# Filling the pipeline of a fused token mixer: an own order of work for each engine ahead of the first slot

**Profiler page.** How to read it: one execution, slowest core, us unless ns; L and a number is a source line. 1 busy time by engine, 2 the same in 40 slices (tenths; PEclk the granted TensorE clock), 3 DMA queues, 4 the chain that set the end, 5 groups by cost and what they waited for, 6 DMA issues and landing times.

```text
span 892.2 us, 14198 instructions
## 1 busy us (share of the span) xinstructions
PE 854.4 (96%) x4108; PEld 425.7 (48%) x4172; DVE 824.0 (92%) x1261; ACT 713.2 (80%) x1171; POOL 684.2 (77%) x654
## 2 busy tenths in 40 slices
PE   2689999999999999999999999999999999999997
PEld 2334444545454444545454454445454454545443
DVE  5999999999999999999999999999999999998862
ACT  4458888888888888888888888888888888888862
POOL 1257878888787878887787878778787877888775
PEclk9689999999999999999999999999999999999999
DMA  9113334333333333333333333333333333331221
GB/s 304 44 36 95 101 100 97 102 111 95 103 100 106 100 94 112 94 105 96 105 100 99 107 100 105 95 100 100 106 100 106 100 98 99 100 104 54 71 66 54
DMA packets 110215, 88.38 MB, mean 99 GB/s; under 512 B 75376, under 2 KB 75376, under 8 KB 110192
## 3 DMA queue, kind: packets, MB, share of 16 engines
q1 hardware_dynamic: 110192, 88.12, 34.4%
HBM read 37.75 MB, written 33.55 MB: 80 GB/s over the span
## 4 chain that ended last, share of the span: by engine, by line
PE 88%; POOL 1%; issue 1%; DVE 0%; ACT 0%; POOLq 0%; ACTq 0%
PE VO_ps L315 12%; PE VO_ps L316 12%; PE R_ps L316 12%; PE R_ps L315 12%; PE VO_ps L314 12%; PE R_ps L314 12%; PE F_ps L325 11%; PE XT L352 6%; POOL gate L717 0%; POOL gate L713 0%; POOL x_sb L727 0%; DVE gate L627 0%; ACT gate L461 0%; POOLq L56 0%; ACT xn L418 0%
## 5 line engine op out<-in xcount | busy, mean ns | idle before, releaser
L713 POOL TENSOR_TENSOR gate<-gate 128x512 f32<-128x512 f32 x128 | 162.8, 1272 | 132.2 <-ACT gate L461 132.2
L314 PE MATMUL VO_ps<-wvo_hi,v_hi 128*128 128x512 f16 x512 | 194.1, 379 | 0.3 <-DVE gate L641 0.3
L314 PE MATMUL R_ps<-wr_hi,r_hi 128*128 128x512 f16 x512 | 194.0, 379 | 0.0
L315 PE MATMUL R_ps<-wr_lo,r_hi 128*128 128x512 f16 x512 | 194.0, 379 | 0.0
L316 PE MATMUL R_ps<-wr_hi,r_lo 128*128 128x512 f16 x512 | 194.0, 379 | 0.0
L315 PE MATMUL VO_ps<-wvo_lo,v_hi 128*128 128x512 f16 x512 | 194.0, 379 | 0.0
L316 PE MATMUL VO_ps<-wvo_hi,v_lo 128*128 128x512 f16 x512 | 194.0, 379 | 0.0
L574 DVE TENSOR_TENSOR_SCAN state<-decay,state,XT 128x512 f32<-128x512 f32 x128 | 162.9, 1273 | 20.5 <-ACT W L400 18.0
L717 POOL TENSOR_TENSOR gate<-gate 128x512 f32<-128x512 f32 x127 | 161.8, 1274 | 18.2
L727 POOL TENSOR_TENSOR x_sb<-x_sb,gate 128x512 f32<-128x512 f32 x127 | 161.7, 1273 | 0.3
L721 POOL TENSOR_TENSOR r_lo<-r,r_hi 128x512 f16<-128x512 f32 x128 | 149.1, 1165 | 16.4 <-ACT r_hi L405 16.4
(11 more groups left out here) (117 smaller groups left out, 1210.8 us busy)
## 6 DMA issues: line engine op xcount, KB each, us to landing
x_sb<-in_L_attn_x_dram SPq DMA_DIRECT2D x128, 256.0 KB, 2.7
out_dram<-x_sb SPq DMA_DIRECT2D x128, 256.0 KB, 2.3
yT<-y SPq DMA_TRANSPOSE x128, 2.5
gate<-in_L_attn_Wr_dram SPq DMA_DIRECT2D x1, 1024.0 KB, 7.8
gate<-in_L_attn_Wo_dram SPq DMA_DIRECT2D x1, 1024.0 KB, 8.8
wv_in<-in_L_attn_Wv_dram SPq DMA_DIRECT2D x1, 1024.0 KB, 11.1
rhs_in<-in_L_ffn_rhs_dram SPq DMA_DIRECT2D x1, 1024.0 KB, 12.3
mix<-n_L_attn_time_mix_v_dram SPq DMA_DIRECT2D x1, 2.0 KB, 3.6
```

What stands on the lines that cost most here:

```text
L314: pe.matmul(bank[:, :], hi[:, g, c, cols], w_hi[:, c, :], start=(c == 0), stop=False)
L315: pe.matmul(bank[:, :], hi[:, g, c, cols], w_lo[:, c, :], start=False, stop=False)
L713: pool.tensor_tensor(sf[:, r % 2, :], sf[:, r % 2, :], f1[:, r % 2, :], ALU.mult).then_inc(silu_done, 1)
```

**Old kernel.**

| what | before |
|---|---|
| median of 3 runs | 893.51 us (893.27 to 895.25) |
| the profiled execution | 893.99 us |
| its span in the profile | 892.2 us |
| PE busy | 854.4 us (96%) |
| DVE busy | 824.0 us (92%) |
| ACT busy | 713.2 us (80%) |
| POOL busy | 684.2 us (77%) |
| PE, share of the chain that ended last | 88% |

**Reference program.**

```python
# x: (8, 2048, 512) f32; all weights 512 x 512 f32; mix and decay vectors have 512 values
def attn(x, time_decay, mix_v, mix_r, Wv, Wr, Wo):
    d = jnp.exp(-jnp.exp(time_decay))
    prev[t] = x[t - 1] + prev[t - 1] * d          # a scan along the sequence
    v_in = x * mix_v + prev * (1.0 - mix_v)
    r_in = x * mix_r + prev * (1.0 - mix_r)
    v = v_in @ Wv.T
    return sigmoid(r_in @ Wr.T) * (v @ Wo.T)

def ffn(x, rhs):                                  # int8 product
    lhs_scale = max(absmax(x, row), 1e-12) / 127
    rhs_scale = max(absmax(rhs, column), 1e-12) / 127
    return (round(x / lhs_scale) @ round(rhs / rhs_scale)) * lhs_scale * rhs_scale

xn = layernorm(x)
out = x + attn(xn, ...) * silu(ffn(xn, rhs))
```

**Modification.** The slots -13 to -2 are replaced by a `fill()` of each engine, a straight list of the same pieces in an order of its own; the pipelined slots begin at -1. The mix and decay vectors are loaded as 12 rows and turned by PE. The largest magnitudes of Wr and Wo are replaced by the sums of magnitudes along each partition's rows, taken by ACT; the maxima over the partitions are taken by turning a broadcast of the four columns on PE and reducing on DVE; the two chains of scales become one. rhs is turned by PE, and its column maxima are four reductions. All four chunks of rhs are scaled on POOL. In the fill, the mixing terms go to PSUM rather than to SBUF. The order of the loads and the PSUM banks change too. Cut to its core (`of(n, ahead)` gives the slot in which tile or chunk n is worked on that far ahead):

```diff
-            for u in range(-LEAD, 1):
-                prepare(u)
+            for u in (-1, 0):
                 slot(u, u)
...
         def _(sp):
+            def fill():
+                for t in range(2):
+                    load_x(t)
+                for k, vector in enumerate((mix_v, mix_r, time_decay)):
+                    sp.dma_start(mixrows[k * HC:(k + 1) * HC, :], vector.rearrange("(c p) -> c p", p=P)).then_inc(mix_loaded, 16)
+                for t in range(2, 8):
+                    load_x(t)
+                load_weight(wo_in, Wo, wo_loaded)
+                load_weight(wv_in, Wv, wv_loaded)
+                load_weight(wr_in, Wr, wr_loaded)
+                load_weight(rhs_in, rhs, rhs_loaded)
+                for t in range(8, 14):
+                    load_x(t)
...
         def _(pe):
+            def fill():
...
+                pe.wait_ge(sums_ready, 2)
+                pe.wait_ge(maxima_ready, 1)
+                spread(Y_ps, wmax).then_inc(bounds_spread, 1)
+                pe.wait_ge(wv_loaded, 16)
+                multiply_wvo(0)
+                pe.wait_ge(wr_ready, 1)
+                turn(wr_in, 2, wr_banks, wr_turned)
+                pe.wait_ge(wr_ready, 2)
+                turn(wr_in, 3, wr_banks, wr_turned)
+                turn_chunk(*of(3, 6))
+                pe.wait_ge(rhs_loaded, 16)
+                pe.wait_ge(wr_ready, 3)
+                turn(rhs_in, 0, rhs_banks, rhs_turned)
...
+                pe.wait_ge(bounds_ready, 1)
+                multiply_wvo(1)
+                pe.wait_ge(colscale_ready, 1)
+                spread(F_ps, colscale)
+                spread(R_ps, colinv).then_inc(scales_spread, 1)
+                pe.wait_ge(wvo_ready, 1)
+                multiply_wvo(2)
+                turn_chunk(*of(4, 6))
+                pe.wait_ge(wvo_ready, 2)
+                multiply_wvo(3)
...
         def _(act):
+            def magnitudes(w, at, loaded, unused):
+                act.wait_ge(loaded, 16)
+                act.activation(unused[:, :, :], w, ACT.Abs, accum_out=wmax[:, at:at + 1]).then_inc(sums_ready, 1)
+            def fill():
+                tables()
+                for t in range(4):
+                    normalise(*of(t, 9))
+                magnitudes(wo_in, 2, wo_loaded, wq)
...
+                magnitudes(wr_in, 1, wr_loaded, qT)
+                normalise(*of(4, 9))
+                mix_x_r(*of(1, 5))
+                mix_x_v(*of(1, 5))
+                upper_wr(0)
...
+                upper_r(*of(2, 5))
+                mix_x_r(*of(3, 5))
+                act.wait_ge(scales_spread, 1)
+                act.copy(rinv[:, :], R_ps[:, :]).then_inc(rinv_ready, 1)
+                mix_x_v(*of(3, 5))
+                upper_wvo(1)
+                scale_rows(*of(2, 4))
+                upper_v(*of(2, 5))
+                upper_wvo(2)
+                upper_r(*of(3, 5))
+                upper_v(*of(3, 5))
+                act.copy(rscale[:, :], F_ps[:, :]).then_inc(rscale_ready, 1)
+                upper_wvo(3)
...
         def _(dve):
+            def weight_scales():
+                dve.wait_ge(bounds_spread, 1)
+                dve.tensor_reduce(wall[:, :], Y_ps[:, :].rearrange("p (k n) -> p k n", n=P), AX_X, ALU.max).then_inc(bounds_ready, 1)
+                dve.wait_ge(bounds_ready, 1)
+                then(dve.tensor_tensor(wall[:, 0:1], wall[:, 0:1], wall[:, 2:3], ALU.mult))
+                then(dve.tensor_scalar(wpow[:, :], wall[:, 0:2], wall[:, 3:4], 1e-30, ALU.mult, ALU.max))
...
+            def column_maximum(c):
+                dve.wait_ge(rhs_turned, c + 1)
+                dve.tensor_reduce(colmax[:, c:c + 1], rhs_banks[c][:, :], AX_X, ALU.max,
+                                  apply_absolute_value=True).then_inc(colmax_done, 1)
...
+            def fill():
...
+                row_maximum(*of(3, 8))
+                dve.wait_ge(wv_loaded, 16)
+                dve.tensor_reduce(wmax[:, 0:1], wv_in[:, :, :].rearrange("p c n -> p (c n)"), AX_X, ALU.max,
+                                  apply_absolute_value=True).then_inc(maxima_ready, 1)
...
+                scan(*of(0, 5))
+                row_scales(*of(3, 8))
+                mix_r_in(*of(0, 5))
+                mix_v_in(*of(0, 5))
+                weight_scales()
+                scan(*of(1, 5))
+                row_sums(*of(8, 13))
+                lower_wr(0)
+                lower_wr(1)
...
+                row_maximum(*of(6, 8))
+                dve.wait_ge(rhs_scaled, HC)
+                dve.tensor_scalar(wq[:, :, :], rhs_in[:, :, :], MAGIC, MAGIC, ALU.add, ALU.subtract).then_inc(wq_ready, 1)
+                lower_wvo(3)
...
         def _(pool):
-                    over_partitions(wall[:, 0:3], wmax[:, 0:3], wr_max, wr_max_all)
-                    over_partitions(wall[:, 3:5], wmax[:, 3:5], wvo_max, wvo_max_all)
+            def fill():
...
+                pool.wait_ge(rinv_ready, 1)
+                scale_columns(0)
+                scale_columns(1)
+                lower_v(*of(2, 5))
+                scale_columns(2)
+                lower_r(*of(3, 5))
+                scale_columns(3)
+                lower_v(*of(3, 5))
+                row_factors(*of(11, 13))
```

More of the change, by code:

```diff
@@ L177, in mixer_kernel, with each_slot @@
         block = ctx.enter_context(nc.Block())
-        LEAD = 13
-        def each_slot(eng, slot, prepare=lambda u: None):
-            for u in range(-LEAD, 1):
-                prepare(u)
+        def each_slot(eng, slot):
+            for u in (-1, 0):
                 slot(u, u)
@@ L192, in each_slot, with of @@
                 slot(u, u)
+        def of(n, ahead):
+            return n - ahead, n - ahead
         def live(u, ahead):
@@ L225, in _, with load_x, load_weight, turn_rows @@
         def _(sp):
[L226 to L235, removed]
+            def load_x(t):
+                sp.dma_start(x_sb[:, t, :], x_rows[bass.ds(t * P, P), :]).then_inc(x_loaded[t], 16)
+            def load_weight(tile, weight, loaded):
+                sp.dma_start(tile[:, :, :], weight.rearrange("(c p) n -> p c n", p=P)).then_inc(loaded, 16)
+            def turn_rows(u, r):
+                wait(sp, y_done, u + 5)
+                wait(sp, q_done, u + 3)
+                sp.dma_start_transpose(yT[:, r % 2, :, :], y[:, r % 2, :]).then_inc(yT_done[r % 2], 16)
+            def fill():
[11 more added lines that the diff above has]
+                    load_x(t)
+                for t in range(3):
+                    turn_rows(*of(t, 4))
             def slot(u, r):
@@ L250, in slot @@
                     sp.dma_start(out_rows[bass.ds(u * P, P), :], x_sb[:, r % RING, :]).then_inc(out_stored[r % RING], 16)
[L252 to L255, removed]
+            fill()
+            for u in range(-1, NT):
                 slot(u, u % SEQ)
@@ L263, in _ @@
             pe.wait_ge(ident_ready, 1)
[L265 to L306, removed]
@@ new lines, in turn, with spread, turn_chunk @@
+            def turn(source, c, banks, turned):
+                for o in range(HC):
+                    last = pe.transpose(banks[c][:, o * P:(o + 1) * P], source[:, o, c * P:(c + 1) * P], ident[:, :])
+                last.then_inc(turned, 1)
+            def spread(bank, values):
+                for c in range(HC):
+                    last = pe.transpose(bank[:, c * P:(c + 1) * P], values[:, c:c + 1].to_broadcast([P, P]), ident[:, :])
+                return last
+            def turn_chunk(u, r):
+                c = (r + 6) % GT
+                g = ((r + 6) // GT) % 2
+                wait(pe, xn_done, u + 6 - c + GT)
+                wait(pe, scan_done, u + 5)
+                for j in range(GT):
+                    last = pe.transpose(XT_ps[r % 2][:, j * P:(j + 1) * P], xn[:, g * GT + j, c * P:(c + 1) * P], ident[:, :])
+                last.then_inc(xT_done, 1)
@@ new lines, in multiply_wvo @@
+            def multiply_wvo(c):
+                for i in range(HC):
+                    last = pe.matmul(wvo_banks[c][:, :], wv_in[:, i, c * P:(c + 1) * P], woT[:, i, :],
+                                     start=(i == 0), stop=(i == HC - 1))
+                last.then_inc(wvo_done, 1)
+            def fill():
+                pe.wait_ge(mix_loaded, 48)
+                pe.transpose(F_ps[:, 0:3 * HC], mixrows[:, :], ident[0:3 * HC, 0:3 * HC]).then_inc(mix_turned, 1)
+                pe.wait_ge(wo_loaded, 16)
+                turn(wo_in, 0, wo_banks, wo_turned)
+                turn(wo_in, 1, wo_banks, wo_turned)
+                turn(wo_in, 2, wo_banks, wo_turned)
+                turn_chunk(*of(0, 6))
+                pe.wait_ge(mix_copied, 1)
+                turn(wo_in, 3, wo_banks, wo_turned)
+                turn_chunk(*of(1, 6))
+                pe.wait_ge(wr_loaded, 16)
+                pe.wait_ge(woT_ready, 2)
+                turn(wr_in, 0, wr_banks, wr_turned)
+                pe.wait_ge(woT_ready, HC)
+                turn(wr_in, 1, wr_banks, wr_turned)
+                turn_chunk(*of(2, 6))
```

(209 more changed lines are left out.)

213 lines of the change are left out of this document (84 added, 129 removed).

**Predicted.** The prediction took DVE, not PE, to limit the fill, with time following the first product's start. 6.9 + 3 - 0.7 - 2 gave about 7 us, so 893.5 falls to 886.5 us, range 883.0 to 891.5 us.

**Outcome.** Change in run time: -1.5%.

| | before | after |
|---|---|---|
| median | 893.39 us (4 runs, 891.71 to 895.25) | 879.24 us (4 runs, 879.03 to 879.38) |
| ratio, 95% interval | 1 | 0.9845 (0.9833 to 0.9856) |
| the profiled execution, its span | 893.99 us, 892.2 us | 879.03 us, 877.2 us |
| first product of a tile | 57.80 us | 44.03 us |
| DVE starts its first pipelined slot | 61.90 us | 47.29 us |

A forecast was written before the change was run, and what follows sets the result against it.

The forecast's parts named there:

- the fill is bound by DVE and the slots behind it do not change: Ahead of the first pipelined slot: DVE busy 9.90 of 10 us between 30 and 40 us; nothing of a slot changes.
- the time moves with the start of the first product: End of the fill: time moves as much as that start, from 57.80 to near 51 us, if DVE's first slot does.
- 6.9 us of long operations: Leaving DVE: maxima of Wr and Wo 4.6 us; strided column maximum 3.7 us for 2.7 us; two rhs scalings 1.3 us.
- 3 us of chain and mixing: On DVE: the merged chain of scales and mixing terms read from PSUM should bring about 3 us more, an estimate.
- a new reduction of 0.7 us: Added on DVE: one more reduction of 512 columns for the maxima over partitions, about 0.7 us against the gain.
- I take 2 us of the gain as lost there: New hand-overs: the one chain of scales waits for ACT's second pass, both weights' halves start behind it; 2 us lost.
- the 7.2 us of the sum: The predicted gain in the fill: 6.9 + 3 - 0.7 - 2, given as about 7 us.
- The way to a slower time: ACT becomes the fill's chain, four weight blocks take 6.12 us each; first product past 60 us, about 896 us; slower 0.08.
- the 2.5 us estimated: ACT's two passes over 2,048 elements: about 2.5 us each, by the cast's 626 ns.

**Why the prediction was wrong in size.**

The main cause of the measured 14.1 us is that DVE, the last engine into the pipelined slots, starts its first one at 47.29 instead of 61.90 us, and the largest part of that is the order of the loads and of DVE's list, which ended the long waits in which DVE stood still in the first 20 us. With the new order and the single chain of scales, but otherwise the old operations, the kernel took 884.10 us, 9.2 us below the 893.31 us of the kernel before beside it, and DVE was idle for 4.41 instead of 11.54 us until its first slot; the other new operations bring the remaining 4.9 us. The chain was not put back by itself. DVE spends 1.24 us on it against 4.12 us on the two chains before, and 1.7 us of those 4.12 us are two small operations that were held up beside POOL in that execution and not in another. So 1.2 to 2.9 us of the 9.2 us may be the chain's, and 6 to 8 us the order's, an estimate from these durations.

- That the fill is bound by DVE and the slots behind it do not change: right. In eight kernels (before, after and six variants) the span is 829.9 to 830.6 us longer than the moment at which DVE starts its first pipelined slot, while that moment moves from 61.90 to 46.67 us.
- That the time moves with the start of the first product, as long as DVE's first slot moves as much: the condition was what mattered. With PE's gap ahead of the last weight block filled in the kernel before, that block took 3.68 instead of 6.12 us, and in the profiled execution the first product began 4.9 us earlier, but the median was only 0.6 us lower, and the interval of its ratio, 0.9985 to 1.0004, holds 1.
- The work that leaves DVE, 6.9 us of long operations and 3 us of chain and mixing less a new reduction of 0.7 us, 9.2 us in all: 11.1 us was measured until the first slot (50.36 to 39.22 us). This term is 1.9 us short, and its 3 us, for which no row was given, is the part that was too small: the chain fell from 4.12 to 1.25 us, and two mixing operations from 1.74 and 1.75 us to 0.74 us each, 4.9 us together.
- **The step that failed: the sum counted what the operations cost, put the new order at nothing, and took the only change in DVE's waiting to be a loss, "I take 2 us of the gain as lost there" for the new hand-overs.** DVE's idle time until its first slot did not grow by 2 us but fell by 3.5 us, from 11.54 to 8.07 us. Together with the 1.9 us this is the 7.4 us between the 7.2 us of the sum and the 14.6 us by which the slot moved. A charge for hand-overs was right in its sign: from the kernel with the new order and most of the old operations (4.41 us idle) to the changed one, idle time grows by 3.7 us. What the sum lacked are the 7.1 us of waiting that the new order, with the single chain, had ended (11.54 to 4.41 us): the kernel before lost 2.75 us waiting for Wr and 3.01 us for POOL in its first 19 us, both visible in its trace, with DVE's other work standing behind these waits in its list.
- The sum hid a second error that went the other way: work taken off DVE was credited in full. With the 4.6 us of maxima of Wo and Wr put back on DVE, and ACT's sums gone, the changed kernel took 1.9 us more, since DVE waited there anyway. Only where DVE no longer waits does work cost its length: a reduction of 2.27 us added ahead of the fourth scan cost 2.4 us.
- Of the order, the loads are the part that was tried by itself: with the transfers back in their old rhythm, weights between the tiles of x, the changed kernel took 883.27 us, about 4 us more, with DVE's work unchanged and its idle time up from 8.07 to 12.47 us. The effects of single parts need not add up to the whole, as one part can fill a wait that another leaves.
- The way to a slower time, ACT as the chain of the fill and every weight block at the low clock, did not come: the two sums took 1.91 and 1.95 us instead of the 2.5 us estimated, and the four blocks of the combined weight 3.60 to 3.70 us each at a granted clock of 1.00.
- Moving the maxima over partitions from POOL to PE is no part of the gain: with POOL's all-reduce back the changed kernel took 878.74 us, and the interval of its ratio, 0.9820 to 0.9862, holds the change's 0.9845.

What stays open: the strided column maximum, the scalings of rhs and the place of the mixing terms were put back only together with the rest. Of the 4.9 us of the new operations (all but the chain) about 3.5 us are theirs (4.9, less 1.9 for the maxima, plus 0.5 for POOL), if parts may be taken from the whole here; which of the three brings how much was not tried. Nor was the order on the engines tried apart from the loads in the kernel before, nor the single chain of scales by itself.

**What to carry to other kernels.**

In a prologue, account for the engine that reaches the steady state last as busy plus idle up to that moment, and price the idle time too: work moved off it is worth its length only where it does not wait, and data loaded earlier can be worth more than a cheaper operation. Load first what the bound engine can work on without anyone's help, and put waits for slow helpers behind it. An operation that is slow on another engine, as POOL's maxima here, need cost nothing if its list reaches it early enough.

**What the runs showed of the hardware.**

- POOL's all-reduce is recorded with 0.37 to 0.39 us, but far more time passes around it. In the kernel before POOL was free at 9.6 us and the first all-reduce began at 17.65 us, though DVE's maximum had been ready at 14.25 us; the second began 6.05 us after POOL's instruction ahead of it, 5.5 us after its maximum was ready. In the changed kernel with POOL's maxima back, the next operation on POOL began 7.3 us after the all-reduce, 4.2 us after the cast that it waits for (done at 25.06 us). The Trainium skill, GPSIMD Engine Reference, section 2.1 (Instruction dispatch), says that the first call of a freshly loaded kernel pays about 6 us of loading that no instruction shows. The 6.05 us ahead of the second all-reduce are of that size; the 8.05 us ahead of the first are more, and here time passes behind the all-reduce too. That loading fills these stretches is not shown by any run here.
- Rounding rhs on DVE took 1.23 us in the kernel before, while POOL was idle, and 2.16 us in the kernel after, beside a subtraction of POOL (44.47 to 45.62 us); POOL's next operation, on four columns, took 1.18 us there and 0.20 us elsewhere. Likewise two mixing operations with both operands in SBUF took 1.74 and 1.75 us before, beside POOL's scaling of rhs. The others took 0.75 us, and with one operand in PSUM all in the fill after take 0.74 us in the mean, beside POOL's work too. In the kernel before two operations on single columns took 0.87 and 1.09 us, each until the POOL subtraction beside it ended; in the execution with PE's gap filled they began 0.3 us ahead of POOL and took 0.12 and 0.16 us. The Trainium skill, SBUF — State Buffer, section "Who interferes with whom", says that DVE and GpSimd share a port pair which one of them holds for a whole instruction, and that a DVE instruction with two SBUF inputs contends with a GpSimd instruction that reads SBUF; it counts tensor_scalar among those that can contend too. The trace agrees with these numbers.
- PE's granted clock was 0.58 in the stretch from 51 to 58 us, near the lower of its two levels (1.2 of 2.4 GHz), after PE had stood idle for 2.86 us; it was 1.00 around the same block when 18 transposes had filled that gap down to 0.89 us.
